# Keys in memory by head, their loads and the first queries on ScalarE's queue, and far levels copied by ScalarE

## The diff under test

- The key parts lie in memory by head, with the six products' rows side by side, so some parts are stored more than once. Each chunk is stored by six transfers where it was one, and a unit's keys are loaded by two transfers where it was twelve.
- Slot 0's first keys and their constant rows are issued by ScalarE after its second rsqrt; half of block 0's query rows and its maxima also go by ScalarE's queue. Each block has its own buffer for the split maxima, and the flag is worked out before block 1's maxima.
- Levels 5 and 6 of the linear attention are copied by ScalarE block by block, in place of VectorE's masked copies.
- The norm's weight is multiplied into Wo once, on VectorE, in place of a product with the gate on GpSimd.

```diff
-K_PART = (0, 0, 0, 1, 1, 2)
+K_ROWS = ((0, 3), (3, 5), (5, 6))
-LOAD = 16 * 2 * 6
+LOAD = 16 * 2
+ROWS = 6 * DH
+K_OUT = 16 * 6
...
-        k_dram = dram("k_dram", [3, XH * DH, SP], BF16)
+        k_dram = dram("k_dram", [XH, ROWS, SP], BF16)
...
             for c in range(NG):
                 sp.wait_ge(s("k_parts"), c + 1)
-                sp.dma_start(k_dram[:, :, KC * c:KC * c + KC].rearrange("i p k -> p i k"),
-                             kp[:, c % KP, :, :]).then_inc(s(f"k_out{c % KP}"), 16)
...
+                for i, (first, last) in enumerate(K_ROWS):
+                    for r in range(first, last):
+                        sp.dma_start(k_dram[:, DH * r:DH * r + DH, KC * c:KC * c + KC], kp[:, c % KP, i, :])\
+                          .then_inc(s(f"k_out{c % KP}"), 16)
...
                 for par in range(2):
-                    for r in range(6):
-                        row = HALF * par + ROW_SPLIT + DH * r
-                        part = k_dram[K_PART[r], bass.ds(head * DH, HG * DH), :]
-                        sp.dma_start(kbuf[row:row + DH, slot, :, :],
-                                     part.rearrange("(a two d) k -> two d a k", two=2, d=DH)[par])\
-                          .then_inc(done, 16)
...
+                    sp.dma_start(kbuf[HALF * par + ROW_SPLIT:HALF * par + ROW_SPLIT + ROWS, slot, :, :],
+                                 k_dram[bass.ds(head, HG)].rearrange("(a two) r k -> two r a k", two=2)[par])\
+                      .then_inc(done, 16)
...
-            for b in range(NB):
-                pool.wait_ge(s("vg_free"), b + 1)
-                gw4 = gw[b].rearrange("p c (h v) -> p (c h) v", v=DV)
-                pool.tensor_tensor(gw4, gw4, rep(gnw[:, :], 1, NC * GH), ALU.mult).then_inc(s("gw"), 1)
...
+            def far_select(b, lv):
+
+                m = 1 << lv
+                act.wait_ge(s("lvl_ps"), lv * NB + b + 1)
+                for n in range(P // 2 // m):
+                    keys = slice(2 * m * n, 2 * m * n + m)
+                    ins = act.activation(a_sc[b][keys, :, 2 * m * n + m:2 * m * n + 2 * m],
+                                         ps[keys, 4 * b:4 * b + 4, :]
+                                         .rearrange("p h (c t) -> p (h c) t", c=NC)[:, :, m * n:m * n + m], ACT.Copy)
+                ins.then_inc(s("a_far"), 1)
...
+            for lv in range(NEAR, LEVELS):
+                for b in range(NB):
+                    far_select(b, lv)
...
             for b in range(NB):
                 rsqrt(b, b + 1, GH * NC)
+            act.wait_ge(s("mask_out"), 48)
+            for i in range(KP):
+                act.wait_ge(s(f"k_out{i}"), K_OUT * len(range(i, NG, KP)))
+            for par in range(2):
+                rows = HALF * par
+                act.dma_start(kbuf[rows + ROW_SPLIT:rows + ROW_SPLIT + ROWS, 0, :, :],
+                              k_dram[par:HG:2].rearrange("a r k -> r a k")).then_inc(s("keys_in0"), 16)
+                act.dma_start(kbuf[rows:rows + 3, 0, :, :], rep(mask_dram, 1, 2)).then_inc(s("k_rows0"), 16)
+                act.dma_start(kbuf[rows + ROW_MAX:rows + HALF, 0, :, :], rep(A["c_krows"], 1, 2)).then_inc(s("k_rows0"), 16)
...
+            act.wait_ge(s("q_out"), 16)
+            for r in range(6):
+                row = HALF + ROW_SPLIT + DH * r
+                act.dma_start(qaug[row:row + DH, 0:PAIRS, :],
+                              q_dram[0, Q_PART[r], 1:XH:2, :, :].rearrange("h d t -> d h t")).then_inc(s("q_in0"), 16)
+            act.wait_ge(s("m_parts"), 1)
+            act.dma_start(m_dram[0].rearrange("i h t -> h i t"), mp[0]).then_inc(s("m_out"), 16)
+            act.wait_ge(s("m_out"), 16)
...
+            dve.wait_ge(s("bound"), 1)
+            query_maxima(0)
+            violation(0)
+            dve.wait_ge(s("bound"), NB)
+            violation(1)
             dve.sem_inc(s("viol"), 1)
...
+            query_maxima(1)
```

More of the change, by code:

```diff
@@ L31 @@
 LEVELS = 7
+NEAR = 5
 SKV = 6404
@@ L144, in build @@
               .rearrange("p (i t) -> p i t", i=3) for b in range(NB)]
+        mp1 = og[1].rearrange("p c n -> p (c n)")[0:XH, 0:3 * TB // 2].bitcast(BF16).rearrange("p (i t) -> p i t", i=3)
         spent = [a_sc[b].rearrange("p k t -> p (k t)").rearrange("p (i t) -> p i t", i=4) for b in range(NB)]
@@ L160, in build @@
         mneg = carve(3, TB)[0:XH]
-        mp = carve(3, TB, dt=BF16)[0:XH]
+        mp0 = carve(3, TB, dt=BF16)[0:XH]
         carve = arena(shared[:, :])
         rden, dsel = carve(TB), carve(P)
+        mp = [mp0, mp1]
         ebits = carve(2, TB).bitcast(I32)
@@ L189, in build @@
         b2 = sb("b2", [P, 1])
-        gnw = sb("gnw", [P, DV])
+        gnw = sb("gnw", [P, 1])
         wo = sb("wo", [P, 2, D])
@@ L248, in build @@
                    (wvg[:, 0, :], A["Wv"]), (wvg[:, 1, :], A["Wg"]),
-                   (gnw[:, :], A["g_norm_w"].partition_broadcast(P)),
+                   (gnw[:, :], A["g_norm_w"].rearrange("(p a) -> p a", a=1)),
                    (wo[:, :, :], A["Wo"].rearrange("(a p) n -> p a n", p=P))],
@@ L306, in _ @@
             load("cst")
+            sp.wait_ge(s("q_zero"), 1)
+            for b in range(NB):
+                for par in range(2):
+                    sp.dma_start(qaug[HALF * par:HALF * par + 3, PAIRS * b:PAIRS * (b + 1), :], A["c_ones"])\
+                      .then_inc(s(f"q_in{b}"), 16)
             for c in range(NG):
                 sp.wait_ge(s("k_parts"), c + 1)
-                sp.dma_start(k_dram[:, :, KC * c:KC * c + KC].rearrange("i p k -> p i k"),
-                             kp[:, c % KP, :, :]).then_inc(s(f"k_out{c % KP}"), 16)
-            for i in range(KP):
-                sp.wait_ge(s(f"k_out{i}"), 16 * len(range(i, NG, KP)))
+                for i, (first, last) in enumerate(K_ROWS):
+                    for r in range(first, last):
+                        sp.dma_start(k_dram[:, DH * r:DH * r + DH, KC * c:KC * c + KC], kp[:, c % KP, i, :])\
+                          .then_inc(s(f"k_out{c % KP}"), 16)
             def load_keys(v, slot, done):
@@ L318, in load_keys, with query_rows @@
                 for par in range(2):
-                    for r in range(6):
-                        row = HALF * par + ROW_SPLIT + DH * r
-                        part = k_dram[K_PART[r], bass.ds(head * DH, HG * DH), :]
-                        sp.dma_start(kbuf[row:row + DH, slot, :, :],
-                                     part.rearrange("(a two d) k -> two d a k", two=2, d=DH)[par])\
-                          .then_inc(done, 16)
[L326 to L334, removed]
+                    sp.dma_start(kbuf[HALF * par + ROW_SPLIT:HALF * par + ROW_SPLIT + ROWS, slot, :, :],
+                                 k_dram[bass.ds(head, HG)].rearrange("(a two) r k -> two r a k", two=2)[par])\
+                      .then_inc(done, 16)
+            def query_rows(b, par):
+                for r in range(6):
+                    row = HALF * par + ROW_SPLIT + DH * r
+                    sp.dma_start(qaug[row:row + DH, PAIRS * b:PAIRS * (b + 1), :],
+                                 q_dram[b, Q_PART[r], par:XH:2, :, :].rearrange("h d t -> d h t"))\
+                      .then_inc(s(f"q_in{b}"), 16)
             def maxima_rows(b, out_done, in_done):
-                sp.dma_start(m_dram[b].rearrange("i h t -> h i t"), mp[:, :, :]).then_inc(out_done, 16)
+                sp.dma_start(m_dram[b].rearrange("i h t -> h i t"), mp[b]).then_inc(out_done, 16)
                 sp.wait_ge(out_done, 16 * (b + 1))
@@ L348, in _ @@
                   .then_inc(s("mask_out"), 16)
[L349 to L353, removed]
             for b in range(NB):
@@ L358, in _ @@
                 sp.wait_ge(s("q_out"), 16 * (b + 1))
[L359 to L369, removed]
+                query_rows(b, 0)
+                if b:
+                    query_rows(b, 1)
+                    sp.wait_ge(s("m_parts"), b + 1)
+                    sp.wait_ge(s("m_out"), 16 * b)
+                    maxima_rows(b, s("m_out"), s(f"m_in{b}"))
+            for par in range(2):
+                rows = HALF * par
+                sp.dma_start(kbuf[rows:rows + 3, 1, :, :], rep(mask_dram, 1, 2)).then_inc(s("k_rows1"), 16)
+                sp.dma_start(kbuf[rows + ROW_MAX:rows + HALF, 1, :, :], rep(A["c_krows"], 1, 2)).then_inc(s("k_rows1"), 16)
             load_keys(0, 1, s("keys_in1"))
@@ L547, in _ @@
                 act.activation(bound[:, b, :], bound[:, b, :], ACT.Exp, scale=0.5).then_inc(s("bound"), 1)
+            act.wait_ge(s("q_out"), 16)
+            for r in range(6):
+                row = HALF + ROW_SPLIT + DH * r
[4 more added lines that the diff above has]
+            act.wait_ge(s("m_out"), 16)
+            for par in range(2):
+                act.dma_start(qaug[HALF * par + ROW_MAX:HALF * par + ROW_MAX + 3, 0:PAIRS, :], m_dram[0, :, par:XH:2, :])\
+                   .then_inc(s("m_in0"), 16)
             act.wait_ge(s("x1T_sb"), NB)
@@ L637, in _ @@
                     if c >= KP:
```

(39 more changed lines are left out.)

## What the kernel has to compute

```python
# gated linear attention, 4 heads, per token t
S = S * exp(g_t)[..., None] + k_t[..., None] * v_t[..., None, :]
o_t = einsum('bhk,bhkv->bhv', q_t, S)
rms = o * rsqrt(mean(o * o, -1) + EPS)
o = rms * g_norm_w * (g * sigmoid(g))
y = o.reshape(B, L, VALUE_DIM) @ Wo
# cross-attention, 16 heads, mask over keys
q = split_heads(query @ Wq + bq);  k = split_heads(key @ Wk + bk);  v = split_heads(value @ Wv + bv)
attn = softmax(einsum('bhqd,bhkd->bhqk', q, k) / sqrt(DH) + mask * -1e9)
```

## Where the time went without the edit

| what | value |
|---|---|
| time, median of 3 runs | 994.32 us (992.63 to 994.8) |
| the profiled execution's own time | 993.71 us |
| its span | 991.9 us |
| TensorE busy | 859.0 us (87%) |
| VectorE busy | 817.7 us (82%) |
| ScalarE busy | 752.7 us (76%) |
| GpSimd busy | 64.6 us (7%) |
| DMA, share of waiting on the chain that ended last | 4% of the span |
| first projection of the linear attention (L1013) starts | 62.61 us |
| last output of the linear attention (L1073) starts its ScalarE square | 151.70 us |
| first score matmul (L1184) starts | 202.56 us |

### One profiled run, no edit

One profiled execution on the slowest core, in us unless ns is written; L12 is line 12 of the kernel. 1 busy time (PEld: TensorE's weight loads), 2 busy tenths in 40 slices (PEclk: granted clock), 3 DMA queues, 4 the chain that ended last, 5 costly groups with the idle time before them and its releaser, 6 DMA issues.

```text
span 991.9 us, 15100 instructions
## 1 busy us (share of the span) xinstructions
PE 859.0 (87%) x6105; PEld 245.9 (25%) x6105; DVE 817.7 (82%) x971; ACT 752.7 (76%) x864; POOL 64.6 (7%) x75
## 2 busy tenths in 40 slices
PE   5875686079999999999999999999999999997896
PEld 3523574011111111111111111111111111115453
DVE  5557975539979997997999799799979979996676
ACT  2335202079999999999999999999999999992111
POOL 3644500000000000000000000000000000000000
PEclk8887567579999999999999999999999999998798
DMA  8320005352014004102400410240041020000000
GB/s 276 104 85 1 2 1 94 111 102 77 1 25 76 3 1 74 30 1 30 74 1 1 78 26 1 28 75 1 1 79 24 1 82 1 2 1 1 1 0 22
DMA packets 20574, 39.49 MB, mean 40 GB/s; under 512 B 3158, under 2 KB 17624, under 8 KB 18824
## 3 DMA queue, kind: packets, MB, share of 16 engines
q1 hardware_dynamic: 20500, 38.48, 17.6%
HBM read 32.01 MB, written 6.46 MB: 39 GB/s over the span
## 4 chain that ended last, share of the span: by engine, by line
DVE 43%; PE 23%; ACT 19%; issue 8%; DMA 4%; POOL 2%; SPq 1%; POOLq 0%; DVEq 0%; ACTq 0%
ACT prob L558 18%; PE ps L1196 8%; DVE shared L859 8%; PE ps L1184 6%; DVE epoly L869 5%; DVE epoly L867 5%; DVE epoly L868 5%; DVE epoly L866 4%; DVE state L862 3%; DVE shared L863 3%; DMA k_dram<-shared 2%; DVE prob L726 2%; PE ps L1287 1%; DVE shared L845 1%; DVE kbuf L709 1%
## 5 line engine op out<-in xcount | busy, mean ns | idle before, releaser
L558 ACT ACTIVATE prob<-ps 128x1024 f32<-128x1024 f32 x736 | 686.2, 1045 | 27.7 <-PE ps L1184 26.5
L1196 PE MATMUL ps<-prob,vaug 128*9 128x512 f32 x2944 | 385.8, 596 | 0.0
L1184 PE MATMUL ps<-qaug,kbuf 64*128 64x512 bf16 x1632 | 285.9, 387 | 35.4 <-DVE shared L859 12.4
L1184 PEld LDWEIGHTS ps<-qaug,kbuf 64*128 64x128 bf16 x1632 | 67.0, 93 | 449.6 <-ACT prob L558 385.0
L859 DVE TENSOR_SCALAR shared<-ps 128x1024 int32<-128x1024 f32 x80 | 97.9, 1224 | 19.4 <-PE ps L1184 17.0
L869 DVE SCALAR_TENSOR_TENSOR epoly<-epoly,shared 128x1024 f32<-128x1024 f32 x80 | 98.0, 1225 | 2.7
L867 DVE SCALAR_TENSOR_TENSOR epoly<-epoly,state 128x1024 f32<-128x1024 f32 x80 | 98.0, 1225 | 2.7
L868 DVE SCALAR_TENSOR_TENSOR epoly<-epoly,state 128x1024 f32<-128x1024 f32 x80 | 98.0, 1225 | 2.7
L866 DVE SCALAR_TENSOR_TENSOR epoly<-state 128x1024 f32<-128x1024 f32 x80 | 97.5, 1219 | 0.0
L1196 PEld LDWEIGHTS ps<-prob,vaug 128*9 128x9 f32 x2944 | 43.8, 88 | 116.7 <-issue 96.5
L863 DVE TENSOR_SCALAR shared<-shared 128x1024 int32<-128x1024 int32 x80 | 55.6, 695 | 2.7
(11 more groups left out here) (202 smaller groups left out, 591.4 us busy)
## 6 DMA issues: line engine op xcount, KB each, us to landing
kbuf<-k_dram SPq DMA_DIRECT2D x96, 204.0 KB
k_dram<-shared SPq DMA_DIRECT2D x17, 288.0 KB, 2.3
qaug<-q_dram SPq DMA_DIRECT2D x24, 64.0 KB
kbuf<-in_c_krows SPq DMA_DIRECT2D x8, 165.8 KB
kbuf<-in_ctxT SPq DMA_DIRECT2D x1, 960.0 KB, 8.1
kbuf<-in_ctxT SPq DMA_DIRECT2D x1, 898.0 KB, 10.0
kbuf<-in_ctxT SPq DMA_DIRECT2D x1, 768.0 KB, 7.3
kbuf<-in_ctxT SPq DMA_DIRECT2D x1, 576.0 KB, 4.4
```

Of the source, the lines that this page charges most:

```text
L558: act.activation(prob[:, i % RING, 2 * a:2 * a + 2, :], ps[:, 2 * (n % 3):2 * (n % 3) + 2, :], ACT.Exp, scale=1.0 / LOG2).then_inc(s("act_ ...
L1184: ins = mm(ps[:, 2 * (n % 3) + i, :], kbuf[half(i), u % 2, a, t * P:t * P + P], qaug[half(i), 2 * u + a, :], start=True, stop=True)
L1196: ins = mm(ps[32 * h:32 * h + DH + 1, 6 + u % 2, :], vaug[:, t, u % NHG * HG + h, :], mine, start=first, stop=last, skip_group_check=True)
```

## Expected

The prediction took the key stage to be bound by the return of a three-deep ring of key parts, and later units as unchanged. Its terms, 12 - 3 - 6.5 = +2.5 us, gave 996.8 us, between 986 and 1006.

## Measured

The kernel now needs 1.1% more time.

The changed kernel took 1004.04 us (1003.54 to 1004.75), the kernel before 993.48 us in the same comparison: a ratio of 1.0109, 95% interval 1.0089 to 1.013. It is slower by about 1.1%. The profiled execution's span went from 991.9 to 1002.9 us.

A forecast was written before the change was run, and what follows sets the result against it.

The forecast's parts named there:

- The step on the key stage: Key parts' ring: six stores for one delay each of eight chain links by 1.5 us, about +12 us.
- The step on the linear attention: Linear attention: dropping GpSimd's gate product saves about 2 us, ScalarE's far copies about 1 us more; together -3 us.
- The step on the lead-in: Before first scores: wide key loads on another queue end block 0's query wait, some 6 us; in all -6.5 us.

## Looking back

### Why the prediction held in direction and missed in its terms

The forecast was 996.8 us, slower by 2.5 us, as a sum of three terms: +12 us in the key stage (up to the linear attention's first matmul), -3 us in the linear attention, -6.5 us in the lead-in (from the second square of that attention's output to the first score). The kernel became slower by about 10.6 us (1004.04 against 993.48 us). The direction held; every term was mis-sized, by +7.0, -4.4 and +5.7 us, together the 8 us that were missing. That the time stayed inside the forecast's 986 to 1006 us is in part luck: without the unforeseen 4.4 us of the linear attention it would have been about 1008 us.

**The main cause is the six store issues per key chunk on SyncE's one queue.** The stage's next step started 19.0 us later than before. With one store a chunk put back, with its narrow loads, it started at 62.8 us against 81.6 us. Six issues of half the size, the same bytes as one store, still gave 80.6 us, while the full doubled bytes in two issues gave 68.0 us. So the issues set the stage, and the extra bytes are the smaller matter.

**The step on the key stage priced an issue at 0.34 us, from the query loads, and added it as a delay of 1.5 us to each of eight links of the chain.** The chain held seven stores, not eight. The stores' issues took 0.60 us, and 0.64 us from one to the next. At that price the queue no longer adds a delay between two chunks; it is hardly ever idle. Its waits for a chunk fell from 37.9 to 1.2 us in total, and 102 issues need 65 us whatever the engines do. The right reading was a rate: six issues a chunk, 3.9 us, against the 2.3 us in which the stage had brought a chunk (two in 4.68 us). Some two thirds of the surprise in the price come from the layout by head: with heads and rows merged into one dimension, an issue of equal bytes took 0.43 us. With six issues at that lower price the stage ended 10.0 us later than with one store (72.8 against 62.8 us), near the 12 us of the forecast.

The Trainium skill, "DMA: Bandwidth & Descriptors", section "Issuing engines are not separate DMA queues", calls the time to initiate a transfer "usually small relative to the DMA itself". For these small stores the trace does not bear it out: 0.60 us of issue stands against a landing of 2.2 us, and as the six issues followed one another on the queue, they were the limit.

**The step on the linear attention (-3 us) had the right mechanisms and sizes too small; it measured -7.4 us.** Taking GpSimd's gate product away gave 2.8 us, not 2: up to the fourth level's second copy the kernel after trailed by 18.41 us (134.83 against 116.42 us), at the next copy by 15.57 us (136.98 against 121.41 us). The forecast took 0.84 us for the undisturbed price of the slowed product, and it is 0.42 us. The Trainium skill, "SBUF — State Buffer", section "SBUF: two separate sides", says that VectorE with two SBUF inputs and GpSimd share a port pair that one of them holds for a whole instruction. The trace agrees: a product of two SBUF tiles of this shape took 2.56 us beside GpSimd's gate product, 0.84 us beside a GpSimd product of 0.68 us, and 0.42 us with GpSimd idle.

The far levels on ScalarE gave 3.4 us, not 1: from the copy just named to the sixteen matmuls ahead of the output the lag fell on from 15.57 to 12.16 us (148.21 against 136.05 us), and with one store a chunk it fell by 3.4 us as well. The forecast had named the overlap, but it is larger: all four of VectorE's final products, about 0.6 us apart, now run under ScalarE's copies; how the 3.4 us divide further is not shown. The other 1.2 us of this stage, 0.6 us in its first projections and 0.6 us in those sixteen matmuls (4.41 against 5.01 us), came at a higher mean granted clock (0.82 against 0.77, and 0.79 against 0.70) and were in no term.

**The step on the lead-in (-6.5 us) failed; it measured -0.8 us.** It held that two wide key loads on another queue would free block 0's query store from its wait behind the keys, worth some 6 us, and that the maxima would go out sooner.
- The store's wait fell by 1.7 us only, from 8.9 to 7.2 us. The keys did not start sooner: ScalarE issues them after its second rsqrt, 2.98 us after the start of the second square of the output, where SyncE had begun with the constant rows 0.05 us and with the keys 2.68 us after it. And the store on SyncE's queue still waited while ScalarE's transfers ended: packets of 13,056 bytes, one row of keys, mask or constants, still started on ScalarE's queue 5.0 us after the store's issue. In the kernel before, block 1's store of the same size, with no keys ahead of it, had taken 2.9 us. The DMA engines as a whole were not full by then (share 0.61 from 188 to 192 us, 0.09 from 192 to 196 us), so it fits that a few of the sixteen, with rows still to move, held the store; which ones the trace does not say.
- The store was issued 1.2 us later after that square than before (24.85 against 23.65 us). The transposes and the output projection ahead of it ran at a mean granted clock of 0.57 where it had been 0.72, and up to block 0's result took 6.5 us where they had taken 5.2 us. The forecast had no term for it.
- The maxima store did go out 3.9 us sooner, counted from that square (34.3 against 38.2 us), and 3.0 of these went back: it landed in 6.2 us in place of 3.2 us. With block 1's query store held back until then it still took 7.0 us. Between the query store's landing and the maxima store's landing lie 8.45 us after the change and 8.85 us before. Issuing block 0's query loads side by side hardly shortened that, which fits that these loads have to drain first.
- The wide loads were worth something, but it went into paying for ScalarE as their issuer. With narrow loads issued by ScalarE the lead-in took 62.2 us, with narrow loads issued by SyncE 51.0 us, with wide loads issued by ScalarE 50.1 us.

With the one store and the narrow loads put back, and the first keys issued by SyncE, the rest of the change ran at 986.7 us, 0.56% faster than the kernel before (0.32% to 0.79%). Wide loads issued by SyncE from a layout that one store can write were not tried; what they would bring remains open.

### What to carry to other kernels

Before a transfer is cut into several, multiply its issues by the price of an issue and set that against the time in which the stage delivers its work: a queue that waits little is a limit, and its waits in the trace say how much room it has. Take the price from an issue of the same dimensions, since equal bytes cost 0.43 or 0.60 us here depending on the layout. Take an engine's price from an instruction with nothing beside it: the 0.84 us here was slowed already. And when transfers move to another queue, ask whether they still share the DMA engines, and whether the issuing engine comes to them later.

### What the runs showed that was not expected

- A store's issue time did not depend on its bytes (0.598 us at 48 KB and at 96 KB) but on its dimensions (0.432 us for the same 48 KB with heads and rows merged).
- Key loads with 8 rows in their slowest dimension kept the DMA engines 0.50 busy, loads of the same keys with 48 rows 1.00. The rate rose less than twofold inside an attention unit, from 79 GB/s (before, 302 to 310 us) to 142 GB/s.
- With the same narrow key loads, ScalarE as their issuer, with its later start, made the lead-in 11 us longer than SyncE did (62.2 against 51.0 us).
